# A feed forward whose norms are applied behind its products, with inner blocks turned between products

**Profiler page.** The page is one execution under the profiler, slowest core; times in us unless marked ns, Lnnn a source line. Parts: engine busy times, 40 slices in busy tenths (PEclk is TensorE's granted clock), DMA queues, the critical chain, the costliest instruction groups (busy, mean ns, idle before and its releaser), DMA issues.

```text
span 1489.6 us, 21291 instructions
## 1 busy us (share of the span) xinstructions
PE 1374.5 (92%) x6882; PEld 1073.8 (72%) x6882; DVE 1022.9 (69%) x1845; ACT 649.2 (44%) x1198; POOL 267.2 (18%) x192
## 2 busy tenths in 40 slices
PE   8999999999999999999999999999838798877986
PEld 6888888878888888888888888888624444443543
DVE  5666665665666666666657665655689888898874
ACT  5443434342443434343333433343326765666645
POOL 2111100110010100011011000100224434344320
PEclk9999999999999999999999999999958898888889
DMA  5011211120110111011010100010000011100000
GB/s 191 8 57 36 70 35 56 35 73 19 50 42 21 42 35 42 21 42 46 24 42 21 42 7 28 7 35 29 15 29 15 15 42 42 42 13 30 28 15 29
DMA packets 14430, 54.93 MB, mean 37 GB/s; under 512 B 2112, under 2 KB 2112, under 8 KB 12096
## 3 DMA queue, kind: packets, MB, share of 16 engines
q1 hardware_dynamic: 14400, 54.55, 10.6%
HBM read 50.35 MB, written 4.19 MB: 37 GB/s over the span
## 4 chain that ended last, share of the span: by engine, by line
PE 76%; DVE 12%; issue 6%; ACT 4%; DMA 0%; SPq 0%; DVEq 0%; POOL 0%; ACTq 0%; POOLq 0%
PE bank L327 16%; PE bank L329 16%; PE bank L328 15%; PE bank L376 4%; PE bank L378 4%; PE bank L377 4%; PE bank L483 2%; PE bank L342 2%; PE bank L358 2%; PE bank L366 2%; DVE hid L1154 2%; DVE bb L1009 2%; DVE amax_h L1144 1%; DVE aa L1024 1%; DVE den L1030 1%
## 5 line engine op out<-in xcount | busy, mean ns | idle before, releaser
L327 PE MATMUL bank<-x_hi,w_hi 128*128 128x512 f32 x1024 | 413.5, 404 | 7.3 <-DVE x_lo L838 6.5
L329 PE MATMUL bank<-x_hi,w_lo 128*128 128x512 f32 x1024 | 401.8, 392 | 0.0
L328 PE MATMUL bank<-x_lo,w_hi 128*128 128x512 f32 x1024 | 399.9, 391 | 0.0
L823 DVE TENSOR_TENSOR resid<-resid,bank 128x512 f32<-128x512 f32 x256 | 173.6, 687 | 150.6 <-PE bank L378 149.9
L1256 POOL TENSOR_TENSOR sq_sum<-sq_sum,o_sq 128x512 f32<-128x512 f32 x64 | 104.6, 1634 | 872.6 <-ACT o_sq L591 872.6
L327 PEld LDWEIGHTS bank<-x_hi,w_hi 128*128 128x128 f32 x1024 | 193.5, 189 | 46.2 <-issue 8.9
L329 PEld LDWEIGHTS bank<-x_hi,w_lo 128*128 128x128 f32 x1024 | 192.8, 188 | 43.1
L328 PEld LDWEIGHTS bank<-x_lo,w_hi 128*128 128x128 f32 x1024 | 193.6, 189 | 37.2
L829 DVE SCALAR_TENSOR_TENSOR gated<-g_t,bank 128x512 f32<-128x512 f32 x64 | 44.0, 687 | 176.2 <-PE bank L358 176.2
L586 ACT ACTIVATE v_t<-bank 128x512 f32<-128x512 f32 x64 | 38.3, 598 | 185.9 <-PE bank L329 185.9
L470 PE MATMUL bank<-tern,xq_hi 128*128 128x512 f16 x256 | 103.4, 404 | 15.5 <-DVE xq_lo L1041 15.5
(11 more groups left out here) (153 smaller groups left out, 2515.6 us busy)
## 6 DMA issues: line engine op xcount, KB each, us to landing
w_raw<-w_ffn SPq DMA_DIRECT2D x32, 512.0 KB, 3.3
raw<-w_heads SPq DMA_DIRECT2D x15, 1024.0 KB, 4.8
raw<-w_heads SPq DMA_DIRECT2D x17, 256.0 KB, 2.8
x_in<-x_rows SPq DMA_DIRECT2D x8, 512.0 KB, 3.3
val<-ctx_t SPq DMA_DIRECT2D x8, 512.0 KB, 3.5
out<-y_out SPq DMA_DIRECT2D x8, 512.0 KB, 2.8
resid<-x_t SPq DMA_DIRECT2D x3, 1024.0 KB, 9.4
resid<-x_t SPq DMA_DIRECT2D x4, 256.0 KB, 4.0
```

Of the source, the lines that this page charges most:

```text
L327: mm(PJ[j % 2][:, :], a, c, start=kt == 0, stop=False)
L328: mm(PJ[j % 2][:, :], a, d, start=False, stop=False)
L329: last = mm(PJ[j % 2][:, :], b, c, start=False, stop=kt == KT - 1)
L823: tt(resid[:, 4 * g + t, :], resid[:, 4 * g + t, :], YB[t % 2][:, :], ALU.add).then_inc(y_added, 1)
```

**Timings so far.**

| | before |
|---|---|
| median of 3 runs | 1492.68 us (1492.28 to 1495.35) |
| the profiled execution | 1491.6 us, span 1489.6 us |
| TensorE products (PE) busy | 1374.5 us, 92% |
| VectorE (DVE) busy | 1022.9 us, 69% |
| ScalarE (ACT) busy | 649.2 us, 44% |
| GpSimd (POOL) busy | 267.2 us, 18% |
| mean granted TensorE clock | 0.956 |

**Computes.**

```python
def layer_norm(x):                       # over the last axis, EPS = 1e-6
    return (x - mean(x)) / sqrt(var(x) + EPS)

def absmax_quant(x):                     # no rounding: scales up, clips just inside, scales back
    gamma = max(abs(x))
    x_hat = clip(x * Q_B / gamma, -Q_B + EPS, Q_B - EPS)
    return x_hat * gamma / Q_B

def bitlinear(x, w):
    gamma = mean(abs(w))
    w_hat = sign(round(w / (gamma + EPS))) * gamma
    return absmax_quant(layer_norm(x)) @ w_hat.T

h = gelu(bitlinear(x2, w_fc))            # 512 -> 2048
x3 = layer_norm_out(x2 + bitlinear(h, w_proj))   # 2048 -> 512
```

**Patch.** The largest value, the scaling by it, the clip and the scaling back are left out. The input norm of the feed forward is taken from the statistics of the norm before it: `x2` is turned as it is, and a factor per token (`sc_fc`) goes into the GELU's scale. The hidden values are turned without centring or scaling; a constant scale from the weights is applied in the split. The centring is done behind the second product, by the column sums of the ternary weights (`col_sum`, sixteen products against ones before the first row) times the negative mean; the deviation's factor is `sc_pr`. `centre` and both passes over `hid` on VectorE are gone, `variance` takes the mean as its bias. The products have two banks (`FC`) instead of four, the turned blocks two (`HT`), and the turns of one block stand between products. Two rows are prepared ahead: `x1` of row b + 2 is normalised and turned in row b. The reciprocal of `den` and the fraction are done in two halves. Core of the diff:

```diff
-        FC = bank[3:5] + bank[0:2]
-        QT = bank[5:7]
-        HT = bank[3:7]
-        PR = [bank[7], bank[2]]
+        FC = bank[2:4]
+        HT = bank[4:6]
+        PR = bank[6:8]
...
+            def turn_h(b, t, j):
+                m = 4 * (BT * b + t) + j
+                pe.wait_ge(gelu_ok, m + 1)
+                wait(pe, hql_ok, m - 1)
+                for i in range(4):
+                    k = 4 * j + i
+                    last = nc.tensor.transpose(HT[j % 2][:, i * P:(i + 1) * P], hid[:, t, k * P:(k + 1) * P],
                                                ident[:, :])
+                last.then_inc(hq_turned, 1)
...
+            def row(b, s, next_row=True, second_row=True):
                 for f in range(4):
+                    fc(b, 0, f)
+                for f in range(4):
+                    fc(b, 1, f)
+                    turn_h(b, 0, f)
+                proj(b, 0, 0, 2)
+                if next_row:
+                    turn_back(b + 1)
+                turn_h(b, 1, 0)
+                turn_h(b, 1, 1)
+                proj(b, 0, 2, 4)
+                turn_h(b, 1, 2)
+                turn_h(b, 1, 3)
+                if next_row:
+                    turn_x2(b + 1, 1 - s)
+                if second_row:
+                    turn_x1(b + 2)
+                proj(b, 1)
+
+            def column_sums():
+                for k in range(FT):
                     c = KT * INNER + k * HID
+                    last = mm(FC[1][:, :], ones16[:, :], tern[:, c // CW, c % CW:c % CW + HID],
+                              start=k == 0, stop=k == FT - 1)
...
-            def centre(b, t):
...
-                fn(hid[:, t, :], hid[:, t, :], ACT.Identity, bias=nmean[:, t:t + 1]).then_inc(cent_ok, 1)
...
+            def result(b, t, s):
+                stt(y_out[:, t, :], col_sum[:, :], nmean[:, t:t + 1], PR[t][:, :], ALU.mult,
+                    ALU.add).then_inc(pr_read, 1)
+                dve.wait_ge(pr_read, n + 1)
+                return step(stt(y_out[:, t, :], y_out[:, t, :], sc_pr[:, t:t + 1], x2[:, s, t, :], ALU.mult, ALU.add))
...
VectorE's row:
+                if next_row:
                     bb_states(b + 1)
                 if not first:
+                    summed = result(b - 1, 1, 1 - s)
+                if next_row:
+                    aa_states(b + 1)
                 if not first:
+                    after(summed)
+                    bn(NO, 1, y_out[:, 1, :])
+                    variances(NO, LN_EPS)
+                if next_row:
+                    invert(b + 1, 0)
+                split_h(b, 0, 0)
+                if next_row:
+                    invert(b + 1, 1)
+                if not first:
+                    shift(NO, b - 1)
+                for j in range(1, 4):
+                    split_h(b, 0, j)
+                if second_row:
+                    input_sum(b + 2)
+                if next_row:
+                    second_stats(b + 1)
+                split_h(b, 1, 0)
...
-                for t in range(BT):
-                    n = BT * b + t
-                    dve.wait_ge(cent_ok, n + 1)
-                    a, q = amax_h[:, t:t + 1], qs_h[:, t:t + 1]
-                    largest = step(v.tensor_reduce(a, hid[:, t, :], axis=AX_X, op=ALU.max,
-                                                   apply_absolute_value=True))
...
-                    ts(hid[:, t, :], hid[:, t, :], q, Q_B, ALU.mult, ALU.min).then_inc(hq_ok, 1)
```

More of the change, by code:

```diff
@@ L30 @@
 RMS_EPS = 1.1920928955078125e-07
-Q_B = 128.0
+X_SCALE = 64.0
+H_SCALE = 8.0
 ABS_HEADS = 4
@@ L300, in _ @@
             load_rows(2)
-            with sp.Fori(1, BATCH - 2) as b:
-                ctx_row, x_row, row_out = sp.snap(b + 1), sp.snap(b + 2), sp.snap(b - 1)
+            load_ctx(2)
+            load_rows(3)
+            with sp.Fori(1, BATCH - 3) as b:
+                ctx_row, x_row, row_out = sp.snap(b + 2), sp.snap(b + 3), sp.snap(b - 1)
                 load_ctx(ctx_row)
+                store(row_out)
                 load_rows(x_row)
-                store(row_out)
             load_ctx(BATCH - 1)
-            for b in range(BATCH - 3, BATCH):
+            for b in range(BATCH - 4, BATCH):
                 store(b)
@@ L441, in turn_back @@
             def turn_back(b):
-                pe.wait_ge(r_ok, b + 1)
-                wait(pe, gelu_ok, 4 * BT * b)
+                pe.wait_ge(r_ok, 2 * b + 2)
                 pe.wait_ge(key_ok, 2 * b + 2)
@@ L449, in turn_back, with turn_x2 @@
                 last.then_inc(r_turned, 1)
-            def turn_xq(b, t):
-                pe.wait_ge(xq_ok, BT * b + t + 1)
-                wait(pe, hql_ok, 4 * BT * b)
-                for kt in range(KT):
-                    last = nc.tensor.transpose(QT[t][:, kt * P:(kt + 1) * P], xq[:, t, kt * P:(kt + 1) * P],
+            def turn_x2(b, s):
+                for t in range(BT):
+                    pe.wait_ge(x2_ok, BT * b + t + 1)
+                    wait(pe, gelu_ok, 4 * BT * b - 1 + t)
+                    for kt in range(KT):
+                        last = nc.tensor.transpose(FC[t][:, kt * P:(kt + 1) * P],
+                                                   x2[:, s, t, kt * P:(kt + 1) * P], ident[:, :])
+                    last.then_inc(xq_turned, 1)
@@ new lines, in fc @@
+            def fc(b, t, f):
+                n = BT * b + t
+                if f == 0:
+                    pe.wait_ge(xqh_ok, n + 1)
+                    pe.wait_ge(xql_ok, n + 1)
+                if t == 0 and f == 1:
+                    pe.wait_ge(xql_ok, n + 2)
+                wait(pe, gelu_ok, 4 * n + f - 1)
+                for kt in range(KT):
+                    c = kt * INNER + f * 512
+                    w = tern[:, c // CW, c % CW:c % CW + 512]
+                    mm(FC[f % 2][:, :], xq_hi[:, t, kt, :], w, start=kt == 0, stop=False)
+                    last = mm(FC[f % 2][:, :], xq_lo[:, t, kt, :], w, start=False, stop=kt == KT - 1)
+                last.then_inc(fc_done, 1)
@@ L460, in fc, with proj @@
+            def proj(b, t, j0=0, j1=4):
                 n = BT * b + t
-                pe.wait_ge(xqh_ok, n + 1)
-                pe.wait_ge(xql_ok, n + 1)
-                for f in range(4):
[L464 to L472, removed]
@@ L474, in turn_hq @@
-            def turn_hq(b, t):
-                n = BT * b + t
[L476 to L494, removed]
-                    c = KT * INNER + k * HID
[L496 to L500, removed]
@@ L503, in _ @@
[L503 to L511, removed]
-                for t in range(BT):
[L513 to L529, removed]
+                if j0 == 0:
+                    wait(pe, pr_read, n - 1)
@@ new lines, in proj @@
+                for j in range(j0, j1):
+                    pe.wait_ge(hqh_ok, 4 * n + j + 1)
+                    pe.wait_ge(hql_ok, 4 * n + j + 1)
+                    for k in range(4 * j, 4 * j + 4):
+                        c = KT * INNER + k * HID
+                        w = tern[:, c // CW, c % CW:c % CW + HID]
+                        mm(PR[t][:, :], hq_hi[:, t, k, :], w, start=k == 0, stop=False)
+                        last = mm(PR[t][:, :], hq_lo[:, t, k, :], w, start=False, stop=k == FT - 1)
@@ L544, in _ @@
             square_totals(1, GROUPS)
+            column_sums()
             turn_back(0)
-            pe.wait_ge(terned, CHUNKS)
+            pe.wait_ge(col_ok, 1)
+            turn_x2(0, 0)
+            turn_x1(1)
+            pe.wait_ge(gate_done, U)
+            pe.wait_ge(squared, U)
             pe.wait_ge(rms_in_ok, 2)
             pe.wait_ge(y_added, 4 * U)
[L549 to L552, removed]
+            row(0, 0)
+            with pe.Fori(0, (BATCH - 4) // 2) as i:
+                row(2 * i + 1, 1)
+                row(2 * i + 2, 0)
+            row(BATCH - 3, 1)
+            row(BATCH - 2, 0, second_row=False)
+            row(BATCH - 1, 1, next_row=False, second_row=False)
         @block.scalar
@@ L652, in copy_key @@
                 act.wait_ge(x1_turned, b + 1)
-                wait(act, r_ok, b)
+                wait(act, r_ok, 2 * b)
                 for c in range(2):
@@ L665, in exps, with split_x2 @@
                     fn(ek2[:, c, :], key[:, c, :], ACT.Exp, bias=u_min[:, c:c + 1]).then_inc(ek2_ok, 1)
-            def split_xq(b, t):
-                act.wait_ge(xq_turned, BT * b + t + 1)
-                fn(xq_hi[:, t, :, :], QT[t][:, :].rearrange("p (a b) -> p a b", a=KT), ACT.Copy).then_inc(xqh_ok, 1)
+            def split_x2(b):
+                for t in range(BT):
+                    act.wait_ge(xq_turned, BT * b + t + 1)
+                    fn(xq_hi[:, t, :, :], FC[t][:, :].rearrange("p (a b) -> p a b", a=KT), ACT.Copy,
+                       scale=X_SCALE).then_inc(xqh_ok, 1)
             def gelu(b, t, f):
@@ L699, in result_norm, with second_norm, input_norm, split_h @@
                        bias=nshift[:, NO, t:t + 1]).then_inc(out_ok, 1)
-            def first_norms(b, final):
+            def second_norm(b):
```

(259 more changed lines are left out.)

186 lines of the change are left out of this document (65 added, 121 removed).

**Forecast.** VectorE was to stop bounding the row, leaving TensorE's work and short waits at 37.5 us per row. Saving 10 us in each of six middle rows gave 1492.7 - 60 = 1432 us, range 1419 to 1450.

**Effect.** Change in run time: -4.2%.

| | before | after |
|---|---|---|
| median, four runs each | 1492.48 us | 1429.59 us (1429.49 to 1429.65) |
| ratio, 95% interval | 1 | 0.9578 (0.9561 to 0.9594) |
| span of the profiled execution | 1489.6 us | 1427.2 us |
| mean granted TensorE clock over the span | 0.956 | 0.986 |
| four middle rows: us per row | 47.6 | 38.8 |

A forecast was written before the change was run, and what follows sets the result against it.

The forecast's parts named there:

- the wait for the quantiser's passes: Feed-forward rows: TensorE waits once per row for VectorE's maximum and scaling before turning blocks; about 9 us per row with input split.
- TensorE's wait and its clock: Middle rows: without the long gap, clock near 1.0, 36 us of work plus 1 to 2 us of waits, 37.5 us.
- 30 us left on VectorE: VectorE per row: about 9 us less for hidden values, a few for input, from 41.8 us; no longer bounds the row.
- The slow and the quick scaling: VectorE's two scalings of hidden values, counted with two maxima in the about 9 us it loses per row.
- no more than a few us at the two ends: First and last rows: column sums fall into idle time, first row fills its longer lead slowly; at most a few us.
- the count of six: Six middle rows were taken to gain 10 us each.
- The way to slower: Two banks of turned blocks, splits behind half reciprocals: TensorE waits 12 us per row, about 1503 us; slower given 0.04.

**Why the prediction was right, and where its terms were off.**

The prediction was 1432 us, and 1429.59 us were measured. Its direction held, and so did its cause, the wait for the quantiser's passes. That the sum came within 2.4 us is luck: two terms missed in opposite ways, and the claim that VectorE no longer bounds the row was wrong.

**The main cause: VectorE no longer has the quantiser's passes ahead of the turns, in an order that lets the freed time through.** With a maximum and a scaling of the hidden values put back on VectorE, for nobody's use, the changed kernel took 1479.2 us: 49.6 of its 62.9 us were gone, and the row grew by 7.3 us for 7.5 us of work. But leaving out the quantiser alone, in the old order, took the kernel only from 1491.4 to 1467.9 us. Neither part is enough: the cancellation alone gave 23.5 us, and the changed kernel with the two passes over the hidden values put back, though nothing waits for them there, 12.2 us (1491.4 to 1479.2). Together they gave some 62 us, 26 more than the sum. The new order with the whole quantiser in it was not run.

**What the order gave.** In the old order without the quantiser TensorE waited up to 3.9 us per row for the next row's fraction on GpSimd, while VectorE was idle for 13.6 of 43.1 us. With that fraction computed for 16 of 256 positions only, the time fell to 1454.2 us, and with the centring left out too, to 1441.7 us. Turns between the products are a smaller part: with them behind the products the changed kernel took 1444.5 us, 14.9 more.

**TensorE's wait and its clock.** The prediction said that TensorE's work stays and that without the long gap its clock would come near full speed: 36 us of work and 1 to 2 us of short waits in a row. The clock did: in four middle rows the granted clock was 0.87 before, the mean of stretches at 1.2 and at 2.4 GHz, and 0.99 after. TensorE's busy time fell from 38.8 to 34.9 us per row without a matmul less. Before, it stood still for up to 8.4 us ahead of the turns; sixteen of them then took 3.65 us at a granted clock of 0.50, and a later sixteen 2.17 us at 0.83. The short waits came out longer than forecast, 3.9 us per row.

**The step that was off: 30 us left on VectorE, which would no longer bound the row.** It still did. VectorE was busy for 34.1 us per row, the chain of waits still ran through it, and the row took 38.8 us where 37.5 were forecast. The durations had been taken from the kernel before, where four scans took 2.4 us. In the changed kernel the same four took 6.7 us, as GpSimd made its two products at the same moment: both wait for the same exponentials. With those products cut to a sixteenth the scans fell back to 2.6 us, VectorE was busy for 30.0 us, the row took 35.05 us and the kernel 1404.3 us. So the estimate of VectorE's own work was close, and what it lacked was the neighbour, which cost up to 25.3 us. The slow and the quick scaling that the prediction counted, 3.4 and 1.3 us, already differed by such a neighbour. The agreement at 30.0 is partly chance: a result step held up by another step of GpSimd, 2.13 us instead of 0.75, is still in it.

**The other term: no more than a few us at the two ends.** They gave 10.7 us, 2.5 up to the second row's first scan and 8.2 behind the last row's. Of the 8.2 us, 4.5 lie in the next to last row, where TensorE's wait of 6.7 us for the scaled hidden values is gone as in the rows before it: this is a seventh row with the same wait, and the count of six left it out. The other 3.7 lie in the last row, where the chain before ran through the last tile's centring, maximum and scaling, 6.1 us from 1464.14 to 1470.24 us. The six rows between gave 51.7 us, 8.6 each, and not 60. The sum had 60 us for the six rows and nothing for the ends, so 8.3 us too much and 10.7 us too little nearly cancelled.

**The way to slower** was that TensorE would wait 12 us per row for a bank of turned blocks, as their splits stand behind the halves of the reciprocal. The wait is there, and it is TensorE's longest in the changed kernel, but it was 16.1 us in five rows, 3.2 us per row.

**What to carry to other kernels.**

Take work off an engine and change the order in one step, if the order was built around that work: here the work alone gave 24 us, the rest of the change with two passes put back 12 us, and both 62. When a new order lets two engines start on the same event, do not take their durations from the old trace; look which steps will then run side by side, and whether both read their inputs from SBUF. A step that the old trace shows at two lengths is a hint at what a neighbour costs. To learn whether an engine sets a row, put back work on it that nobody waits for, and compare what the row grows by with what was added.

**What the hardware showed that was not expected.**

VectorE and GpSimd hold each other up, a whole instruction at a time. In one row of the changed kernel the four scans took this long (shortest, median and longest, ns; two were short and two long):

```profile
L1027 DVE TENSOR_TENSOR_SCAN bb<-ew,ek x4: 659/1732/2776, 1232.4 to 1236.3; 128x256 f32<-128x256 f32 x4
```

GpSimd's and VectorE's work at that time, by start and length in us:

```profile
1232.54 2.71 POOL L1291 TENSOR_TENSOR t<-ek,val 128x1024 f32<-128x1024 f32 x1 [7.23 <-ACT ek L676]
1235.74 2.78 POOL L1294 TENSOR_TENSOR t<-ek,val 128x1024 f32<-128x1024 f32 x1
...
1239.15 2.17 POOL L1305 TENSOR_TENSOR den<-bb,ek 128x1024 f32<-128x1024 f32 x1 [0.63 <-DVE bb L1027]
1244.30 2.18 POOL L1301 TENSOR_TENSOR num<-aa,t 128x1024 f32<-128x1024 f32 x1 [2.98 <-DVE aa L1040]
```

```profile
1233.02 2.78 DVE L1027 TENSOR_TENSOR_SCAN bb<-ew,ek 128x256 f32<-128x256 f32 x1
...
1238.99 0.71 DVE L1096 SCALAR_TENSOR_TENSOR y_out<-col_sum,nmean,bank 128x512 f32<-128x512 f32 x1
1239.74 2.13 DVE L1099 SCALAR_TENSOR_TENSOR y_out<-y_out,sc_pr,x 128x512 f32<-128x512 f32 x1
1241.79 2.42 DVE L1040 TENSOR_TENSOR_SCAN aa<-ew,t 128x256 f32<-128x256 f32 x4
...
1245.27 3.34 DVE L1048 RECIPROCAL den<-den 128x512 f32<-128x512 f32 x1
...
1268.66 0.75 DVE L1096 SCALAR_TENSOR_TENSOR y_out<-col_sum,nmean,bank 128x512 f32<-128x512 f32 x1
1269.44 0.75 DVE L1099 SCALAR_TENSOR_TENSOR y_out<-y_out,sc_pr,x 128x512 f32<-128x512 f32 x1
```

A scan takes 0.66 us by itself, and up to 2.78 us beside a product of 2.71 to 2.78 us: it waits the product out, and is not slowed in proportion. The scan that began at 1233.02 us ended at 1235.80, 0.55 us after the product beside it. GpSimd is held up too: the same product took 2.35 us in the kernel before, beside no scan. The step at 1239.74 us, with two inputs in SBUF, took 2.13 us next to GpSimd's sum and 0.75 us at 1269.44 us, when GpSimd did nothing; the slow one, too, ended 0.55 us after that sum. The step with one input in SBUF and one in a bank took 0.71 and 0.75 us, and the reciprocal, with one input, kept its 3.3 us beside GpSimd's sums.

The kernel before already showed this, in other steps. One row of it, VectorE's steps and GpSimd's:

```profile
1259.17 1.65 DVE L1126 TENSOR_SCALAR sc_fc<-sc_fc,wscale 128x2 f32<-128x2 f32 x1
...
1263.08 0.20 DVE L1130 TENSOR_SCALAR sc_pr<-sc_pr,wscale 128x2 f32<-128x2 f32 x1
...
1277.72 3.38 DVE L1154 TENSOR_SCALAR hid<-hid,qs_h 128x2048 f32<-128x2048 f32 x1
...
1283.71 1.29 DVE L1154 TENSOR_SCALAR hid<-hid,qs_h 128x2048 f32<-128x2048 f32 x1
```

```profile
1258.45 2.34 POOL L1293 TENSOR_TENSOR t<-ek,val 128x1024 f32<-128x1024 f32 x1
...
1277.67 2.34 POOL L1312 TENSOR_TENSOR num<-num,key 128x1024 f32<-128x1024 f32 x1
```

A step on two columns took 1.65 us beside a product, and its like 0.20 us without one; the scaling of the hidden values took 3.38 us beside a sum, and 1.29 us in the next tile, where GpSimd did nothing. By these differences, an estimate, about 3.5 us of a row before were the same hold-up. Both steps read one tensor and one column, so steps with two tensors are not the only ones that it meets.

The Trainium skill, "SBUF — State Buffer", section "Who interferes with whom", states this as a rule: a VectorE instruction with two inputs in SBUF contends with a GpSimd instruction that reads SBUF, and whichever comes second is blocked for the whole of the first. The trace agrees for the scans and the result step: 2.78 us against 0.66 us, and 2.13 us against 0.75 us.
